# In the last step of a two-layer graph attention kernel, SyncE issues a transfer that ScalarE issued, and ScalarE's copies change order

## The chip, the cores and the metric

One Trainium2 chip, all 8 cores, one program on each. The batch is cut into 8 equal parts and no core talks to another. The metric is the device time of one execution in microseconds, that of the slowest core.

## What is computed

`x` holds 128 graphs of 128 nodes with 512 features, and `adj` is one 128x128 adjacency for all of them. Two layers follow each other; each is masked attention with 8 heads of 64 and a residual with layer norm. Layer 0 has an output projection, layer 1 has none.

```python
# layer 0
x = layernorm(x + attention(x, adj, Wq, bq, Wk, bk, Wv, bv) @ Wo + bo)
# layer 1
x = layernorm(x + attention(x, adj, Wq1, bq1, Wk1, bk1, Wv1, bv1))
# attention: q, k, v = x@W + b per head; scores = q k^T / 8 + mask; softmax; weights @ v
```

## The kernel before

**Tiling.** A core has 16 graphs, in 4 quads of 4 graphs (graph 0 to 3 of a quad; the text counts graphs so). Each quad goes through each layer, which makes 8 steps `s` = 0 to 7; `LAST` is 7. In step `s` the core makes keys, queries and scores of quad-layer `s`, and the attention and the layer norm of the ones before. Products with weights run as three float32r products of high and low parts (L512, L521).

**The last step.** `last_step()` of each engine is written out by hand; each engine works through its list in order and waits on semaphores. `a = LAST - 1` is the quad-layer before the last one ("the old quad"), `LAST` the last ("the last quad").

- **TensorE**: after keys, queries and scores of the last quad and the attention of the old quad come `values(LAST, 0)`, `values(LAST, 1)`, `attend_tokens(LAST, 0)`, `values(LAST, 2)`, `attend_tokens(LAST, 1)`, `attend_tokens(LAST, 2)`, `last_values(0)`, `last_values(1)`, `last_attention(0)`, `last_attention(1)`. L521 are the values, L569 the attention of a graph of the last quad, L579 the two halves of the values of graph 3. `attend_tokens(LAST, b)` waits for two things: for the turned probabilities of graph `b` (`prob_t_in[b]` at its full count, four DMAs) and for its values copied out of PSUM by ScalarE (`v_set`).
- **ScalarE**: softmax's exponentials (L773), the copies of the values (`values_out`, L766, halves at L782), and the end of layer norm of most graphs (`normalise_rows`, L787, which waits for `shift_set` of GpSimd). It also issues `carry_attention(act, a, 2)` and `carry_attention(act, a, 3)`.
- **VectorE**: masks, 32x32 transposes of probabilities (`turn_blocks`, L963) and of the old quad's attention (`turn_attention`, L990), statistics of layer norm (L1009, L1013, L1015), the residual of graphs 0 to 2 of the last quad (L1003), of graph 3 in halves (L1025, L1027) and its last normalisation (L1037). Its order at the end: statistics of the old quad's graphs 0, 1, 2, 3, then graphs 0, 1, 2 and the halves of graph 3 of the last quad.
- **GpSimd**: `normalise_probs` (L1180), the residual of the old quad (`residual1`, L1200, which waits for `at1_in[b]`), the reciprocal root (L1188) and the shift (L1193).
- **SyncE**: a queue of DMA issues, with waits among them. `carry_attention` (L316) moves the turned attention of a graph of the old quad across partitions into `att_lo`; `turn_probs` (L374) does it with the probabilities into `prob_t`; `store_y` (L309) stores a result.

Both helpers issue four DMAs:

```python
def carry_attention(eng, a, b):
    need(eng, sum_set, QB * a + b - 3)
    eng.wait_ge(at1_blocks_set, blocks_before(a, b) + 1)
    for n in range(BLK):
        eng.dma_start(...).then_inc(at1_in[b], 16)
```

`blocks1(b)`, the source, is `x_turned` for graphs 0 and 1, `bo_row` for graph 2 and `bv_row` for graph 3: the tile names tell the graphs apart in the trace. The source of `turn_probs(LAST, b)` is `prob_t` for graph 0, `turned_last` for graph 1 and `prob` for graphs 2 and 3.

Of the kernel before, what the change touches and what calls it, by code (L numbers as in the profile page):

```python
# [47 lines left out]
def adj_resnorm_kernel(nc, x_tok, x_feat, adj, wts, biases, out):  # L48
# [3 lines left out]
    with ExitStack() as ctx:  # L52
# [155 lines left out]
        def need(eng, semaphore, value):  # L208

            if not isinstance(value, int) or value > 0:  # L210
                eng.wait_ge(semaphore, value)
# [16 lines left out]
        def layer_of(quad):  # L228
            return quad // G if 0 <= quad < 2 * G else None

        def v_of(quad, b):
            return v_first[quad % 2] if b == 0 else v_other[b - 1]
# [13 lines left out]
        def value_bank(s, b):  # L246
            return b if s == 0 and b > 0 else END_VALUES.get((s, b), V_BANK[b])
# [20 lines left out]
        def blocks_before(a, b):  # L268

            return QB * (a - G) + b  # L270
# [10 lines left out]
        def res_of(a, b):  # L281

            return (x_raw if a == LAST else x_res)[b][:]

        def blocks1(b):

            return (x1_turned + [bo_row[:], bv1_row[:]])[b]

        def attention_turned(b):

            return att_lo[:, b, :].bitcast(F32).rearrange("p (r c f) -> p r c f", r=BLK, c=NC)

        def turned_of(a, b):

            if a == LAST and b == 1:
                return turned_last[:].rearrange("p (n k) -> p n k", n=BLK)
            if b < 2:
                return prob_t[b + 1][:]
            return prob[b - 2][:].rearrange("p a c n -> p (a c n)").rearrange("p (n k) -> p n k", n=BLK)
# [4 lines left out]
        def store_y(eng, a, b):  # L304
            if a == LAST and b == QB - 1:
                eng.wait_ge(last_ln_set, 1)
            else:
                eng.wait_ge(ln_set, QB * a + b + 1)
            eng.dma_start(out[a - G, b], res_of(a, b)).then_inc(y_out[b], 16)  # L309
# [6 lines that stand above are left out]
                eng.dma_start(attention_turned(b)[:, n].rearrange("p c f -> p (c f)"),  # L316
                              blocks1(b)[n * SQ:(n + 1) * SQ].rearrange("p (n k) -> p n k", n=BLK)
                              ).then_inc(at1_in[b], 16)
# [5 lines left out]
        def _(sp):  # L324
# [7 lines left out]
            def load_next(n, h):  # L332
                sp.dma_start(w_lo[n[0]][:, 2 * h:2 * h + 2, :].bitcast(F32),
                             w_next[n].rearrange("(c p) n -> p c n", p=P)[:, 2 * h:2 * h + 2, :]
                             ).then_inc(w_next_in[n][h], 16)
# [18 lines left out]
            def load_res(a, b):  # L354
                if a == LAST:

                    sp.wait_ge(x_lo_set, X_BEFORE + QB * (LAST + 1))

                elif a > G:
                    sp.wait_ge(y_out[b], 16 * (a - G))  # L360
                elif a > 0:
                    sp.wait_ge(x1_tok_out[b], 16 * a)
                src = x_tok[a, b] if a < G else x1_tok[a - G, b]
                sp.dma_start(res_of(a, b), src).then_inc(last_x_in[b] if a == LAST else x_in[b], 16)

            def turn_probs(a, b):

                need(sp, att_done, QB * a + b - 3)
                if b == 1 or b == 2 and a < LAST:

                    sp.wait_ge(prob_t_in[b - 1], 64 * (a + 1))
                sp.wait_ge(turned_set, 2 * (QB * a + b) + 2)
                for n in range(BLK):
                    sp.dma_start(prob_t[b][:, n], turned_of(a, b)[n * SQ:(n + 1) * SQ]).then_inc(prob_t_in[b], 16)  # L374
# [11 lines left out]
            def finished(f, b):  # L386
                if layer_of(f) == 0:
                    store_x1(f, b)
                else:
                    store_y(sp, f, b)  # L390

            def step(s):
                a, f = s - 1, s - 2
                la, lf = layer_of(a), layer_of(f)
                if la is not None:
                    turn_probs(a, 2)
                if lf is not None:
                    finished(f, 0)
                    finished(f, 1)
                if la is not None:  # L400
                    turn_probs(a, 3)
                if lf is not None:
                    finished(f, 2)
                    finished(f, 3)
                    for b in range(QB):
                        load_res(a, b)
                    if s == LAST - 1:
                        for b in range(QB):
                            load_res(LAST, b)

                if s == G - 1:
                    sp.wait_ge(w_next_out, 16 * 3)
                    sp.wait_ge(k_done, NC * G)
                    for h in range(2):
                        load_next("k1", h)
                    sp.wait_ge(q_done, NC * G)
                    for h in range(2):
                        load_next("q1", h)
                if s == 0:
                    for n in SECOND:  # L420
                        sp.dma_start(w_next[n], wts[n]).then_inc(w_next_out, 16)
                if s == LAST:
                    carry_attention(sp, a, 0)
                    turn_probs(LAST, 0)
                    carry_attention(sp, a, 1)
                    turn_probs(LAST, 1)
                    turn_probs(LAST, 2)
                    turn_probs(LAST, 3)
                    for q in range(a, LAST + 1):
                        for b in range(QB):  # L430
                            store_y(sp, q, b)
                    return

                if s + 2 <= LAST:
                    for b in range(QB):
                        load_raw(s + 2, b, layer_of(s + 2))
                if la == 1:
                    carry_attention(sp, a, 0)
                    carry_attention(sp, a, 1)
                turn_probs(s, 0)  # L440
                turn_probs(s, 1)
                if s == G - 1:
                    sp.wait_ge(v_done, QB * G)
                    for h in range(2):
                        load_next("v1", h)
# [28 lines left out]
            for s in range(2 * G):  # L474
                step(s)
# [255 lines left out]
        def _(act):  # L731
# [30 lines left out]
            def values_out(s, b):  # L762
                act.wait_ge(v_done, QB * s + b + 1)

                need(act, att_done, QB * (s - 1) + b + 1 if b > 0 else QB * (s - 2) + 1)
                act.activation(v_of(s, b)[:], ring[value_bank(s, b)][:], ACT.Copy).then_inc(v_set, 1)  # L766
# [18 lines left out]
            def normalise_rows(a, b):  # L785
                act.wait_ge(shift_set, QB * (a - LAST + 1) + b + 1)
                act.activation(res_of(a, b), res_of(a, b), ACT.Identity, bias=shift[b], scale=rstd[b]  # L787
                               ).then_inc(ln_set, 1)
# [53 lines left out]
            def last_step():  # L842
                a = LAST - 1
                for m in range(NC):
                    keys_out(LAST, m)
                for m in range(NC):
                    queries_out(LAST, m)
                values_out(a, 1)
                exps(LAST, 0)
                exps(LAST, 1)  # L850
                exps(LAST, 2, [0])
                values_out(a, 2)
                exps(LAST, 2, [1])
                values_out(a, 3)
                exps(LAST, 3)
                values_out(LAST, 0)
                carry_attention(act, a, 2)
                carry_attention(act, a, 3)
                values_out(LAST, 1)
                normalise_rows(a, 0)  # L860
                values_out(LAST, 2)
                normalise_rows(a, 1)
                normalise_rows(a, 2)
                normalise_rows(a, 3)
                last_values_out(0)
                last_values_out(1)
                for b in range(QB - 1):
                    normalise_rows(LAST, b)

            for s in range(LAST):  # L870
                step(s)
            last_step()


# [438 lines left out]
```

## Time and profile before

| | us |
|---|---|
| device time, median of 3 (392.36 to 393.11) | 392.36 |
| device time of the profiled execution | 392.23 |
| its span, core 2, the slowest (the others 387.5 to 389.2) | 390.4 |
| TensorE busy in the span | 380.3 (97%) |
| VectorE busy | 247.9 (63%) |
| ScalarE busy | 205.1 (53%) |
| GpSimd busy | 176.1 (45%) |

The times in a trace row are microseconds from the start of the span. PE is TensorE's matmuls, PEld its weight loads, DVE VectorE, ACT ScalarE, POOL GpSimd, SPq and ACTq the DMA issues of SyncE and ScalarE. Issues are not counted as busy. The change touches only the last 30 us of the span, so the views are those of that stretch.

### The profile page before, as it was taken

How to read it: one execution, taken by the hardware profiler on the slowest of the kernel's cores; microseconds unless marked ns; L12 is line 12 of the kernel's file. 1: busy time of each engine (PE TensorE's matmuls, PEld its weight loads, DVE VectorE, ACT ScalarE, POOL GpSimd, SP SyncE). 2: the span in 40 equal slices, each digit the busy share in tenths (PEclk: the TensorE clock that was granted, in tenths of full speed). 3: DMA queues.
4: the chain of work that ended last, by engine and by line, in shares of the span. 5: the costliest groups of instructions: out<-in, count | busy, mean ns of one | idle time of the engine just before them, and what ended most of it. 6: DMA issues, size and time to landing. Idle time of an engine off the chain costs nothing.

```text
span 390.4 us, 7484 instructions; the slowest of 8 cores (387.5 to 390.4 us)
## 1 busy us (share of the span) xinstructions
PE 380.3 (97%) x2490; PEld 322.2 (83%) x2490; DVE 247.9 (63%) x893; ACT 205.1 (53%) x651; POOL 176.1 (45%) x174
## 2 busy tenths in 40 slices
PE   6999999999999999999999999999999999999993
PEld 6988887888888888889888898888888888888883
DVE  3552944384941949708499666792499529829856
ACT  3654963493232951428944269033484339528533
POOL 1150267243855428616209637464057304513573
PEclk9999999999999999999999999999999999999997
DMA  7999974513468043679433683356627671665684
GB/s 193 269 232 211 172 226 103 173 38 73 125 169 248 1 109 80 187 183 304 101 119 88 181 235 94 79 151 151 214 47 169 178 255 36 144 178 182 153 230 163
DMA packets 55191, 60.94 MB, mean 156 GB/s; under 512 B 6464, under 2 KB 39488, under 8 KB 55104
## 3 DMA queue, kind: packets, MB, share of 16 engines
q1 hardware_dynamic: 51168, 58.62, 56.8%
q10 hardware_dynamic: 3984, 1.84, 2.0%
q8 instruction: 20, 0.33, 0.4%
q14 instruction: 19, 0.16, 0.1%
HBM read 27.93 MB, written 15.73 MB: 112 GB/s over the span
## 4 chain that ended last, share of the span: by engine, by line
PE 83%; DMA 4%; SPq 4%; DVE 3%; ACT 2%; ACTq 2%; issue 1%; POOL 1%; POOLq 0%; DVEq 0%
PE ring L512 38%; PE ring L521 31%; PE ring L548 6%; PE ring L559 6%; PE ring L490 2%; SPq L374 2%; DMA prob_t<-prob_t 2%; ACTq L316 2%; ACT prob L773 2%; DMA x_raw<-x_feat 2%; SPq L316 1%; DVE norm L1009 1%; DVE prob L945 1%; DMA prob_t<-prob 1%; DVE x_raw L1003 1%
## 5 line engine op out<-in xcount | busy, mean ns | idle before, releaser
L1180 POOL TENSOR_TENSOR prob<-prob,inv_sum 128x512 f32<-128x512 f32 x64 | 66.9, 1071 | 98.8 <-DVE inv_sum L953 98.8
L945 DVE CUSTOM_DVE_ANT_0 prob<-ring,mask 128x128 f32<-128x128 f32 x256 | 55.3, 286 | 84.6 <-PE ring L548 84.6
L773 ACT ACTIVATE prob<-prob,neg_max 128x128 f32<-128x128 f32 x256 | 99.0, 394 | 11.3 <-DVE neg_max L945 11.3
L753 ACT ACTIVATE k_full<-ring,bk_col 128x512 f32<-128x512 f32 x32 | 37.2, 1212 | 69.2 <-PE ring L512 65.7
L1170 POOL TENSOR_TENSOR xt_lo<-x_raw,xt_hi 128x512 fp32r<-128x512 f32 x30 | 42.1, 1422 | 26.8 <-DVE xt_hi L903 26.8
L759 ACT ACTIVATE q_full<-ring,bq_col 128x512 f32<-128x512 f32 x32 | 22.1, 690 | 57.8 <-PE ring L512 57.8
L512 PE MATMUL ring<-xt_hi,w_hi_q 128*128 128x512 f32 x128 | 50.2, 392 | 0.0
L512 PE MATMUL ring<-xt_hi,w_lo_q 128*128 128x512 f32 x128 | 49.8, 389 | 0.0
L512 PE MATMUL ring<-xt_lo,w_hi_q 128*128 128x512 f32 x128 | 49.8, 389 | 0.0
L773 ACT ACTIVATION_READ_ACCUMULATOR prob<-prob,neg_max 128x1 f32 x256 | 49.6, 194 | 0.0
L521 PE MATMUL ring<-w_hi_v,xt_hi 128*128 128x512 f32 x124 | 49.3, 398 | 0.0
L521 PE MATMUL ring<-w_hi_v,xt_lo 128*128 128x512 f32 x124 | 48.3, 390 | 0.0
L521 PE MATMUL ring<-w_lo_v,xt_hi 128*128 128x512 f32 x124 | 48.3, 389 | 0.0
L512 PE MATMUL ring<-xt_hi,w_hi_k 128*128 128x512 f32 x120 | 46.8, 390 | 0.0
L512 PE MATMUL ring<-xt_lo,w_hi_k 128*128 128x512 f32 x120 | 46.7, 389 | 0.0
L512 PE MATMUL ring<-xt_hi,w_lo_k 128*128 128x512 f32 x120 | 46.7, 389 | 0.0
L1188 POOL TENSOR_TENSOR norm<-norm,minus_half 128x1 f32<-128x1 f32 x32 | 18.2, 569 | 53.1 <-DVE norm L1015 51.4
L548 PEld LDWEIGHTS ring<-k_full,q_full 64*128 64x128 f32 x512 | 29.2, 188 | 2.8 <-issue 2.8
L548 PE MATMUL ring<-k_full,q_full 64*128 64x128 f32 x512 | 30.7, 275 | 0.0
L1175 POOL TENSOR_TENSOR x_res<-x_res,bo_row 128x512 f32<-128x512 f32 x16 | 20.0, 1279 | 22.3 <-DMA x_res<-x_tok 22.3
L512 PEld LDWEIGHTS ring<-xt_hi,w_hi_q 128*128 128x128 f32 x128 | 24.0, 188 | 5.2 <-issue 0.2
L512 PEld LDWEIGHTS ring<-xt_lo,w_hi_q 128*128 128x128 f32 x128 | 24.0, 188 | 5.2 <-issue 0.2
(100 smaller groups left out, 687.8 us busy)
## 6 DMA issues: line engine op xcount, KB each, us to landing
x_raw<-x_feat SPq DMA_DIRECT2D x32, 256.0 KB, 5.8
prob_t<-prob SPq DMA_DIRECT2D x64, 128.0 KB, 2.7
prob_t<-prob_t SPq DMA_DIRECT2D x60, 128.0 KB, 2.7
x_res<-x_tok SPq DMA_DIRECT2D x28, 256.0 KB, 4.9
x_feat<-x_turned SPq DMA_DIRECT2D x64, 64.0 KB, 2.1
x_tok<-x_res SPq DMA_DIRECT2D x16, 256.0 KB, 2.4
out<-x_res SPq DMA_DIRECT2D x12, 256.0 KB, 2.9
att_lo<-x_turned SPq DMA_DIRECT2D x24, 64.0 KB, 2.1
```

The lines of the kernel that those rows point to most:

```text
L512: last = pe.matmul(ring[bank][:], wp[:, c, cols], xp[:, c, :], start=(c == 0 and n == 0), stop=(c == NC - 1 and n == 2))
L521: last = pe.matmul(ring[bank][:], xp, wp[:, c, :], start=(c == 0 and n == 0), stop=(c == NC - 1 and n == 2))
L548: last = pe.matmul(ring[2 * b + e][:, c * NODES:(c + 1) * NODES], q_full[rows, c, tok], k_full[rows, c, tok], start=True, stop=True)
L559: last = pe.matmul(ring[att_bank(a, b)][e * HD:(e + 1) * HD, c * NODES:(c + 1) * NODES], v_of(a, b)[:, h * HD:(h + 1) * HD], by_head(prob_ ...
L753: act.activation(key_columns(m), key_bank_view(s, m), ACT.Identity, bias=bk_col[layer_of(s)][:, m:m + 1]).then_inc(k_set, 1)
L759: act.activation(q_full[:, m, :], ring[m][:], ACT.Identity, bias=bq_col[layer_of(s)][:, m:m + 1]).then_inc(q_set, 1)
L773: last = act.activation(prob[b][:, i, n, :], prob[b][:, i, n, :], ACT.Exp, bias=neg_max[b][:, i, n:n + 1], scale=-1.0, accum_out=row_sum[b ...
L945: last = dve.tensor_tensor_reduce(prob[b][:, i, n, :], score_bank(b, i)[:, n, :], mask[layer][:], -SCALE, BIG, ALU.add, ALU.min, neg_max[b ...
L1170: pool.tensor_tensor(features(xt_lo[s % 2], b), raw_view(raw), features(xt_hi[s % 2], b).bitcast(F32), ALU.subtract).then_inc(x_lo_set, 1)
L1175: pool.tensor_tensor(x_res[b][:], x_res[b][:], bo_row[:], ALU.add).then_inc(x_res_set, 1)
L1180: pool.tensor_tensor(prob[b][:, i], prob[b][:, i], inv_sum[b][:, i, :].unsqueeze(2).to_broadcast([P, NC, NODES]), ALU.mult).then_inc(norm_ ...
L1188: pool.tensor_tensor(rstd[b], var_eps[b], minus_half[:], ALU.pow).then_inc(rstd_set, 1)
```

## The change

SyncE issues the transfer of graph 3's turned attention between those of graph 1's turned attention and graph 1's probabilities. ScalarE no longer issues it. ScalarE also normalises the old quad's graph 1 ahead of the copy of the last quad's values of graph 2, and no longer behind it.

```diff
@@ SyncE, step(s), s == LAST
                     carry_attention(sp, a, 0)
                     turn_probs(LAST, 0)
                     carry_attention(sp, a, 1)
+                    carry_attention(sp, a, 3)
                     turn_probs(LAST, 1)
                     turn_probs(LAST, 2)
                     turn_probs(LAST, 3)
@@ ScalarE, last_step()
                 values_out(LAST, 0)
                 carry_attention(act, a, 2)
-                carry_attention(act, a, 3)
                 values_out(LAST, 1)
                 normalise_rows(a, 0)
+                normalise_rows(a, 1)
                 values_out(LAST, 2)
-                normalise_rows(a, 1)
                 normalise_rows(a, 2)
                 normalise_rows(a, 3)
                 last_values_out(0)
```

## Rows read from the trace of the kernel before

**Rows 1.** Cores view, with span and mean granted TensorE clock of each core.

```profile
core 2: 390.4 us, clock 0.994
core 1: 389.2 us, clock 0.992
```

**Rows 2.** Timeline of ScalarE: start, duration, line, operation, tiles, idle before it.

```profile
366.93 0.60 ACT L766 ACTIVATE v_first<-ring 128x512 f32<-128x512 f32 x1 [1.14 <-PE ring L521]
366.99 3.24 ACTq L316 DMA_DIRECT2D att_lo<-bo_row  x4
370.33 4.00 ACTq L316 DMA_DIRECT2D att_lo<-bv_row  x4
374.43 0.60 ACT L766 ACTIVATE v_other<-ring 128x512 f32<-128x512 f32 x1 [6.91 <-issue]
374.93 0.80 ACT L787 ACTIVATE x_res<-x_res,shift,norm 128x512 f32<-128x512 f32 x1
375.63 0.58 ACT L766 ACTIVATE v_other<-ring 128x512 f32<-128x512 f32 x1
```

**Rows 3.** Timeline of TensorE, same columns: last values, attention of graphs 1 and 2, last attention.

```profile
369.22 0.39 PE L521 MATMUL ring<-w_hi_v,xt_lo 128*128 128x512 f32 x1
...
374.27 0.39 PE L521 MATMUL ring<-w_hi_v,xt_lo 128*128 128x512 f32 x1
375.17 4.06 PE L569 MATMUL ring<-v_other,prob_t 128*64 128x64 f32 x64 [0.52 <-ACT v_other L766]
379.16 0.39 PE L579 MATMUL ring<-w_hi_v,xt_hi 128*128 128x256 f32 x1
...
382.22 2.14 PE L569 MATMUL ring<-v_other,prob_t 128*64 128x64 f32 x32
```

**Rows 4.** Timeline of GpSimd around the old quad's residuals.

```profile
373.33 1.30 POOL L1200 TENSOR_TENSOR x_res<-att_lo,x_res 128x512 f32<-128x512 f32 x1
374.58 0.55 POOL L1188 TENSOR_TENSOR norm<-norm,minus_half 128x1 f32<-128x1 f32 x1
375.23 0.27 POOL L1193 TENSOR_SCALAR shift<-norm 128x1 f32<-128x1 f32 x1
377.00 1.28 POOL L1200 TENSOR_TENSOR x_res<-att_lo,x_res 128x512 f32<-128x512 f32 x1 [1.50 <-DMA att_lo<-bv_row]
```

**Rows 5.** Timeline of VectorE to the end of the kernel.

```profile
378.31 0.69 DVE L1009 BATCH_NORM_STATS2 norm<-x_res 128x6 f32<-128x512 f32 x1 [2.55 <-POOL x_res L1200]
379.33 0.69 DVE L1003 TENSOR_TENSOR x_raw<-ring,x_raw 128x512 f32<-128x512 f32 x1
384.58 0.42 DVE L1025 TENSOR_TENSOR x_raw<-ring,x_raw 128x256 f32<-128x256 f32 x1
385.39 0.41 DVE L1025 TENSOR_TENSOR x_raw<-ring,x_raw 128x256 f32<-128x256 f32 x1
387.35 0.55 DVE L1037 TENSOR_SCALAR x_raw<-x_raw,norm 128x512 f32<-128x512 f32 x1 [0.67 <-POOL norm L1188]
```

**Rows 6.** Timeline of SyncE's DMA issues, one step earlier and in the tail.

```profile
347.85 3.05 SPq L374 DMA_DIRECT2D prob_t<-prob  x4
...
362.46 2.49 SPq L374 DMA_DIRECT2D prob_t<-prob_t  x4
365.05 2.50 SPq L316 DMA_DIRECT2D att_lo<-x_turned  x4
367.66 2.59 SPq L374 DMA_DIRECT2D prob_t<-turned_last  x4
370.35 6.72 SPq L374 DMA_DIRECT2D prob_t<-prob  x8
```

**Rows 7.** The same, cut at single issues: fourth of graph 2, fourth of graph 3.

```profile
373.21 1.12 SPq L374 DMA_DIRECT2D prob_t<-prob  x1
376.46 0.60 SPq L374 DMA_DIRECT2D prob_t<-prob  x1
```

**Rows 8.** DMA view, fourth issues: KB, us to landing; probabilities 0, 2, 3, attention 2.

```profile
prob_t<-prob_t SPq DMA_DIRECT2D x1, 128.0 KB, 2.8
prob_t<-prob SPq DMA_DIRECT2D x1, 128.0 KB, 3.5
prob_t<-prob SPq DMA_DIRECT2D x1, 128.0 KB, 2.8
att_lo<-bo_row ACTq DMA_DIRECT2D x1, 64.0 KB, 4.0
```

**Rows 9.** Core 7: fourth issue for graph 2's probabilities, and TensorE's weight loads waiting for it.

```profile
372.34 0.59 SPq L374 DMA_DIRECT2D prob_t<-prob  x1
375.43 2.00 PEld L569 LDWEIGHTS ring<-v_other,prob_t 128*64 128x64 f32 x32 [0.26 <-DMA prob_t<-prob]
```

## The prediction

> **What bounds the kernel now.** TensorE is busy for 97% of the span (table above), but the change adds and removes no matmul. What can move is the order of waits in the last 25 us, so I read the cores view first and then that stretch engine by engine. Core 2 sets the time, 1.2 us above the next one [rows 1], and all rows below but one group are its own. The reader should hold three tracks side by side.
>
> *ScalarE* copies graph 0's values at 366.93 and then issues eight DMAs, for graph 2's attention (3.24 us) and for graph 3's (4.00 us). Only then, at 374.43, comes the copy of graph 1's values [rows 2], though TensorE had made them by 369.6 (369.22 + 0.39) [rows 3].
>
> *TensorE* ends the values of graph 2 at 374.66 (374.27 + 0.39) and stands 0.52 us until that copy is done. From 375.17 on it has no gap. Two graphs' attention takes 4.06 us, so graph 2's begins at 375.17 + 2.03 = 377.20. The half values start at 379.16, the last attention at 382.22, and it ends at 384.36 [rows 3].
>
> *VectorE* is the one whose wait ends last. GpSimd's residual of the old quad's graph 3 waits 1.50 us for the DMAs that ScalarE issued last, and starts at 377.00 [rows 4]. VectorE's statistics of that graph wait for it until 378.31 and from there VectorE is busy without a gap: 1.02 us for this graph, then three times 1.75 us for graphs 0 to 2, which is 384.58, and the halves of graph 3 at 384.58 and 385.39 [rows 5]. The second half's input was ready at 384.36 on TensorE. So the end is VectorE's, and TensorE is 385.39 - 384.36 = 1.03 us ahead of it.
>
> **The change part by part.**
>
> *ScalarE loses four issues.* It has issued graph 2's by about 370.3 and copies graph 1's values at 370.3 where it did at 374.43 [rows 2]. The copy takes 0.60 us, so it is done at 370.9, long before 374.66 when TensorE is free. The wait of 0.52 us for ScalarE is gone; what TensorE waits for next are the probabilities.
>
> *VectorE and GpSimd.* SyncE now issues graph 3's attention behind graph 1's, from 367.66 to 370.25 (the place and length of the group that stands there now [rows 6]). Its fourth issue starts at 369.6, and even with the 4.0 us that graph 2's took beside it [rows 8] it is in by 373.7, and GpSimd is not free for it before the shift of graph 1 ends at 375.50 (375.23 + 0.27) [rows 4]. The residual starts at 375.55 in place of 377.00: 1.45 us earlier. The statistics follow at 376.86, graphs 0 to 2 of the last quad are done at 384.58 - 1.45 = 383.13, and VectorE would be able to take the halves from there. It is no longer the bound if TensorE is later than that.
>
> *SyncE gets four issues, ahead of three groups of probabilities.* This is the price. A group of four issues, with ScalarE quiet, takes 2.49 to 2.59 us and the next begins 0.1 us later [rows 6]. At 2.55 + 0.1 each, graph 3's attention starts at 367.66, graph 1's probabilities at 370.35, graph 2's at 373.0 and graph 3's at 375.65. Before they started at 367.66, 370.35 and about 374.4 [rows 6, 7]. So graph 2's moves by 2.65 us at its start, but its four issues had stretched to about 4 us while ScalarE issued too: the fourth started at 373.21 [rows 7]. Now the fourth starts 1.95 us after the first, at 374.95. That is 1.74 us later, and not 2.65.
>
> *When graph 2's probabilities land.* The row of the fourth issue says 3.5 us in the crowded stretch and 2.8 us for the same transfer when SyncE issues alone, graph 0's and graph 3's [rows 8]. Such a landing is counted from the start of the issue: on core 7, 372.34 [rows 9] plus the 3.0 us of its transfer is 375.34, and TensorE, which stood there for it, goes on at 375.43. Before, on core 2: 373.21 + 3.5 = 376.7, half a microsecond ahead of 377.20. After: 374.95 + 2.8 = 377.75, and TensorE starts at about 377.8. I take 2.8 and the short issues, because the new stretch has SyncE alone from 370.3 on; the rows nearest to it are those of graph 3, which also follow another group directly. Bounds: the shortest issues (2.49, so 1.87 us to the fourth) and 2.8 us give 367.66 + 2 x 2.59 + 1.87 + 2.8 = 377.5; issues as in the slowest group that SyncE issued by itself (3.05 us [rows 6]) and the crowded 3.5 us [rows 8] give 370.35 + 3.15 + 2.3 + 3.5 = 379.3.
>
> *Graph 1's probabilities* land at 370.35 + 1.95 + 2.8 = 375.1, so TensorE starts their attention at 375.2, as before (375.17), only with another cause. It ends at 377.2, and then it stands for graph 2's until 377.8. Net slip: 0.6 us. The half values, 3.06 us, and the last attention, 2.14 us [rows 3], are queued behind and slip with it: the last attention ends at 384.36 + 0.6 = 384.96.
>
> *Graph 3's probabilities* land at 375.65 + 1.95 + 2.8 = 380.4, before they are needed at 382.8. No cost; the cover is 2.4 us. The stores of the old quad, which stand behind it in SyncE's queue, begin about 1.1 us later (378.2 for 377.1), and the last of them must be out by about 386; no cost.
>
> *ScalarE's swap.* The old quad's graph 1 is normalised when its shift is there, 375.50, and the copy of graph 2's values follows 0.70 us behind it: it starts at 376.2 for 375.63, and is done at 376.8 [rows 2, 4]. TensorE wants it at 377.8, so it costs nothing, with 1.0 us of cover. If the probabilities came early, this copy would be late next, at 376.9.
>
> **Sum.** The second half's residual on VectorE starts at max(383.13 + 0.81, 384.96 + 0.04) = 385.0 for 385.39. After it nothing changes: the statistics, the root, the last normalisation and the last store. The gain is 0.4 us. The profiled execution had 392.23 us for a span of 390.4, 1.8 us around it; 0.4 less is 391.8. The median of the runs is 0.13 above that execution, which makes 392.0 us.
>
> *A rule beside it.* TensorE waits for issues here, since four of them take 2.5 us and the data land 2.8 us after the last [rows 6, 8]. The Trainium skill, "DMA: Bandwidth & Descriptors", section "Issuing engines are not separate DMA queues", has it that transfers of several engines run interleaved on the same 16 DMA engines, and that to start them from several at once saves only issue time, which it calls usually small relative to the DMA. By that rule the move costs little on SyncE; it speaks for the first rival below. By the rows the issue time of the group is as long as the landing, which is why the sum goes by issues.
>
> **The rivals.**
>
> 1. *The transfers end when the DMA engines have done the work, whoever issues.* The work ahead of graph 2's probabilities is the same before and after: attention of graphs 2 and 3, probabilities of graph 1. Then they land at about 376.7 as now. TensorE would go through graph 1 at 374.7 and start graph 2 when ScalarE's swapped copy is done, 376.9, which is 0.3 us ahead of before. The last attention ends at 384.06, VectorE takes it at 384.1: a gain of 1.3 us, 391.1 us. For it: the issues stretched when both queues issued [rows 6, 7]. Against: in the quiet rows the issue alone takes 2.5 us a group, and the fourth can't start before about 374.7, so a landing of 2.0 us would be needed, below each row of this transfer.
>
> 2. *SyncE's queue becomes the bound (slower).* Three groups of 512 KB follow each other without a pause, and no such run of three is in the trace. If issues stretch and landings stay crowded, graph 2's probabilities land at 379.3 and TensorE starts at 379.4: 2.2 us later than now. The last attention ends at 386.56, VectorE goes at 386.6 for 385.39: 1.2 us slower, 393.6 us. It decides from a landing of 377.20 + 1.03 = 378.2 on: up to there the change gains, behind it each tenth is a tenth lost. For it: the slow group at 347.85 [rows 6] and an issue of 1.12 us [rows 7]. Against: that long issue ended with ScalarE's last one, and the group behind it was quick at once.
>
> 3. *It changes nothing at the end*, since another core, which has less slip, sets the time, or TensorE's slip of 0.6 is really 1.0: 392.4 us.
>
> **How the numbers follow.** The forecast has 0.5, rival 1 0.2, rival 2 0.15, rival 3 0.15. Two tenths of a per cent are 0.78 us, about what a measurement of this kernel can tell from no change. The forecast's own range is 391.6 (landing at 377.5 gives a gain of 0.7) to 392.5. The range that holds 8 in 10 reaches to rival 1's time and half way to rival 2's: 391.0 to 393.2. Faster by over 0.2%: rival 1 and a fifth of the forecast, whose fast end lies near that line, 0.30. Slower by over 0.2%: most of rival 2, 0.13. Within: 0.57.
>
> **What the profile after would show.** Right: ScalarE's copy of graph 1's values near 370.3; GpSimd's residual of graph 3 without a wait for a DMA; TensorE's idle time ahead of L569 put down to prob_t, 0.5 us before graph 1 and again about 0.6 before graph 2; VectorE with a gap ahead of the halves of graph 3, L1025, waiting for TensorE. Wrong: no gap before graph 2's attention (rival 1), or SyncE's groups of over 2.8 us and a gap of over 1 us there (rival 2). The forecast falls if the fourth issue of graph 2's probabilities isn't near 375, or if its landing isn't near 2.8.

## The result and the profile after

The changed kernel took **394.85 us** (median of 7 runs, 393.38 to 395.57) and the kernel before, beside it, 392.59 us (7 runs, 392.36 to 393.70). The ratio over all these runs is 1.0044 (that of the two medians alone would be 1.0058), 95% interval 1.0029 to 1.0059: **slower by 0.4%**. The forecast was 392.0 us and its range ended at 393.2. In a later set of runs the same kernel gave 393.77 us beside 392.58 (ratio 1.0035, 1.0020 to 1.0051). In the later sets a few executions ran slow, at a granted clock near 0.8 or 0.9 on some cores; the ratios and mean spans below leave these out.

The cores view of the profile after (span, mean granted TensorE clock) answers to [rows 1]:

```profile
core 0: 391.5 us, clock 0.985
core 2: 388.8 us, clock 0.999
core 5: 392.7 us, clock 0.984
```

Two things in it were not in the prediction: the cores now differ by 4.2 us (2.9 before), and cores with a long span tend to have a low clock. The profile shows core 5, and that core's rows can't be laid on core 2's of before without a common mark. The mark is ScalarE's copy of `v_first`. These are its first and last ones on core 2 and on core 5, in ScalarE's timeline after:

```profile
33.82 0.60 ACT L767 ACTIVATE v_first<-ring 128x512 f32<-128x512 f32 x1 [2.09 <-PE ring L522]
365.13 0.60 ACT L767 ACTIVATE v_first<-ring 128x512 f32<-128x512 f32 x1 [1.14 <-PE ring L522]
36.92 0.60 ACT L767 ACTIVATE v_first<-ring 128x512 f32<-128x512 f32 x1 [2.09 <-PE ring L522]
368.23 0.60 ACT L767 ACTIVATE v_first<-ring 128x512 f32<-128x512 f32 x1 [1.14 <-PE ring L522]
```

Both cores need 331.31 us from the first copy to the last. All eight do within 0.1 us, before and after. What differs between cores and executions up to there lies in the first 34 us (core 5 is 3.1 us behind core 2), and no part of the change is there. So below I count times from the last `v_first` copy, as "tail" times: before, core 2's copy was at 366.93 [rows 2] and its tail was 23.47 us. In the eight cores the tail was 22.8 to 23.8 us before, mean 23.36, and 23.5 to 25.7 after, mean 24.24.

**TensorE**, core 5 after, timeline (start, us, line, operation, idle before it), which answers to [rows 3]. L569 has become L570, L579 L580:

```profile
376.89 2.15 PE L570 MATMUL ring<-v_other,prob_t 128*64 128x64 f32 x32 [0.94 <-DMA prob_t<-turned_last]
379.57 2.19 PE L570 MATMUL ring<-v_other,prob_t 128*64 128x64 f32 x32 [0.52 <-DMA prob_t<-prob]
381.69 0.58 PE L580 MATMUL ring<-w_hi_v,xt_hi 128*128 128x256 f32 x1
382.07 0.41 PE L580 MATMUL ring<-w_lo_v,xt_hi 128*128 128x256 f32 x1
...
383.31 0.28 PE L580 MATMUL ring<-w_lo_v,xt_hi 128*128 128x256 f32 x1
383.43 0.28 PE L580 MATMUL ring<-w_hi_v,xt_lo 128*128 128x256 f32 x1
...
385.42 2.14 PE L570 MATMUL ring<-v_other,prob_t 128*64 128x64 f32 x32
```

The two stands are there, both put down to `prob_t`, as forecast. What follows was not: the half values start one every 0.21 us at first and one every 0.12 us later. In windows of 2 us of the same core the clock is the ninth value, behind the engines (1.00 is 2.4 GHz, 0.50 is 1.2 GHz):

```profile
376.00:378.00 2.00, 1.10 (x18) 1.11 (x20) 0.93 (x4) 1.29 (x2) 1.90 (x4) 1.00 0.84 218
378.00:380.00 2.00, 1.48 (x26) 1.35 (x24) 1.90 (x5) 0.97 (x2) 1.26 (x4) 0.95 0.84 202
380.00:382.00 2.00, 2.00 (x31) 1.89 (x30) 1.86 (x6) 0.66 (x1) 0.81 (x2) 0.50 0.93 267
382.00:384.00 2.00, 2.00 (x13) 2.00 (x13) 1.86 (x6) 0.00 (x0) 0.81 (x2) 0.69 0.98 376
```

A *stand* is here a time in which TensorE waits idle. Behind the two stands the granted clock fell from 1.00 to 0.50 and came back while the half values ran. Core 2 of the same execution stood as well, 0.67 and 0.56 us, and kept its clock:

```profile
376.26 2.14 PE L570 MATMUL ring<-v_other,prob_t 128*64 128x64 f32 x32 [0.56 <-DMA prob_t<-prob]
378.33 0.39 PE L580 MATMUL ring<-w_hi_v,xt_hi 128*128 128x256 f32 x1
...
381.39 2.14 PE L570 MATMUL ring<-v_other,prob_t 128*64 128x64 f32 x32
```

From the first half product to the start of the last it took 2.85 us on cores 2, 3 and 4, which is also what all cores took before, and 3.12, 3.43, 3.52, 3.69 and 4.46 us on cores 1, 7, 5, 6 and 0. The last attention starts 16.2 us into the tail on the three and 16.85 to 18.3 us on the five. Before, no core's granted clock falls in the tail until TensorE has ended its work.

**SyncE**, core 5, timeline, with one issue cut out of the second row (answers to [rows 6, 7]):

```profile
368.69 2.44 SPq L316 DMA_DIRECT2D att_lo<-bv_row  x4
371.25 3.46 SPq L374 DMA_DIRECT2D prob_t<-turned_last  x4
374.80 4.99 SPq L374 DMA_DIRECT2D prob_t<-prob  x8
...
372.46 1.61 SPq L374 DMA_DIRECT2D prob_t<-turned_last  x1
```

Graph 3's attention and the eight issues of graphs 2 and 3 are as quick as I took them, 2.44 and 2.5 us a group. Graph 1's group isn't: one issue of 1.61 us stretches it to 3.46 (3.1 to 3.85 on the eight cores).

**GpSimd, VectorE**, core 5 (answers to [rows 4, 5]):

```profile
376.40 1.27 POOL L1200 TENSOR_TENSOR x_res<-att_lo,x_res 128x512 f32<-128x512 f32 x1
...
377.71 0.69 DVE L1009 BATCH_NORM_STATS2 norm<-x_res 128x6 f32<-128x512 f32 x1 [1.00 <-POOL x_res L1200]
...
386.72 0.42 DVE L1025 TENSOR_TENSOR x_raw<-ring,x_raw 128x256 f32<-128x256 f32 x1 [2.66 <-PE ring L570]
...
387.61 0.42 DVE L1025 TENSOR_TENSOR x_raw<-ring,x_raw 128x256 f32<-128x256 f32 x1
```

The residual of graph 3 waits for no transfer, and its statistics start 9.48 us into the tail where it was 11.38: VectorE gained 1.9 us, and then stood 2.66 us for TensorE.

### The profile page after: what moved, and what is told of

It is laid out like the page before. It is cut to its first block, busy times and chain, and to the rows that moved or that the text cites. A ratio compares the mean times of both kernels' runs of the same rounds, so it can differ in the third digit from the quotient of the medians.

```text
span 392.7 us, 7484 instructions; the slowest of 8 cores (388.5 to 392.7 us)
## 1 busy us (share of the span) xinstructions
PE 380.3 (97%) x2490; PEld 322.0 (82%) x2490; DVE 248.8 (63%) x893; ACT 205.5 (52%) x651; POOL 177.0 (45%) x174
## 4 chain that ended last, share of the span: by engine, by line
PE 79%; DVE 5%; DMA 4%; SPq 4%; issue 3%; POOL 2%; ACT 2%; POOLq 0%; DVEq 0%
PE ring L513 37%; PE ring L522 29%; PE ring L549 6%; PE ring L560 5%; PE ring L491 2%; SPq L374 2%; DMA x_raw<-x_feat 2%; DMA prob_t<-prob_t 2%; ACT prob L774 2%; DVE prob L945 1%; POOL x_res L1200 1%; SPq L316 1%; DVE norm L1009 1%; DMA prob_t<-prob 1%; POOL prob L1180 1%
## 5 line engine op out<-in xcount | busy, mean ns | idle before, releaser
L774 ACT ACTIVATE prob<-prob,neg_max 128x128 f32<-128x128 f32 x256 | 98.9, 393 | 11.3 <-DVE neg_max L945 11.3
L1188 POOL TENSOR_TENSOR norm<-norm,minus_half 128x1 f32<-128x1 f32 x32 | 19.1, 598 | 53.7 <-DVE norm L1015 49.2
```

The lines of the kernel that those rows point to most:

```text
L774: last = act.activation(prob[b][:, i, n, :], prob[b][:, i, n, :], ACT.Exp, bias=neg_max[b][:, i, n:n + 1], scale=-1.0, accum_out=row_sum[b ...
L1188: pool.tensor_tensor(rstd[b], var_eps[b], minus_half[:], ALU.pow).then_inc(rstd_set, 1)
```

## The experiments

Since the first 34 us differ by up to 4 us from core to core, I give besides the time the **mean span**: the mean of the eight core spans, averaged over the executions, against that of the kernel before beside it (388.70, 388.74 and 388.83 us in the three sets, each with a standard error of 0.05; the others 0.04 to 0.12). The times in the second column are medians.

| kernel | us | ratio, 95% interval | mean span against before |
|---|---|---|---|
| changed, again | 393.77 | 1.0035 (1.0020 to 1.0051) | +1.16 |
| ScalarE's swap undone | 393.27 | 1.0029 (1.0013 to 1.0045) | +0.95 |
| stands alone, in the kernel before | 393.76 | 1.0032 (1.0015 to 1.0049) | +1.16 |
| changed, six products in the stands | 393.72 | 1.0020 (1.0006 to 1.0035) | +0.92 |
| changed, four products in the stands | 393.04 | 1.0014 (0.9995 to 1.0032) | +0.37 |
| before, copy ahead of the transfer | 392.63 | 1.0002 (0.9988 to 1.0017) | +0.12 |
| changed, transfer behind graph 1's | 394.13 | 1.0044 (1.0026 to 1.0063) | +1.94 |
| before, ScalarE's transfers early | 391.59 | 0.9977 (0.9961 to 0.9993) | -0.93 |
| the same, graph 2's values first | 391.53 | 0.9979 (0.9963 to 0.9994) | -1.02 |
| changed, both halves in the stands | 391.71 | 0.9985 (0.9974 to 0.9996) | -0.31 |
| changed, one half in the first stand | 391.43 | 0.9974 (0.9958 to 0.9990) | -1.05 |

### The changed kernel again

> The changed kernel unchanged, beside the ones that it is compared with. Within a core the time from 34 us to the last copy of v_first is the same in all profiles (331.3 us), and only the first 34 us differ between cores and executions by up to 4 us, so I compare the mean over the eight core spans as well as the time. If the loss is all in the tail, the mean span is 0.9 us over before (the mean of the tails of the first profile: 24.24 for 23.36), about 389.6, and the time 1 to 2 us over before; if something ahead of the tail was changed too, the mean span is 1.9 us over before as in the first runs (390.6).

The mean span is 389.90 us, 1.16 over before; it was 390.62 in the first seven runs. The 0.7 us more of the first runs didn't come again. In the one of them that was profiled they lie ahead of the tail: the mark stands at 366.15 us in the mean of its eight cores, for 365.39 before and 365.48 in this profile. As the stretch from the first `v_first` copy to the last takes 331.3 us in all of them, they were lost in the first 34 us, where the change touches nothing; why stays open. In this profile the half values took 3.56 to 4.48 us on four cores and 2.85 on the other four, and the tail's mean was 24.34.

### Is it the stands, without any DMA moved?

```diff
 (kernel before, TensorE)
                 values(LAST, 2)
+                pe.wait_ge(eps_set, QB * a + 3)
                 attend_tokens(LAST, 1)
+                pe.wait_ge(sum_set, QB * a + 4)
                 attend_tokens(LAST, 2)
```

> The kernel before, with two waits more on TensorE and no DMA, no copy and no order changed: ahead of the attention of the last quad's graph 1 it also waits for VectorE's third statistics of the old quad, ahead of graph 2's for GpSimd's last residual of the old quad. By the timeline of before it then stands about 1.2 us and 0.4 us, as the changed kernel does. Theory A (the clock): in the changed kernel five cores of eight fell from a granted clock of 1.0 to 0.5 behind those two stands, and lost 0.6 to 2.2 us by it; then the same happens here with no DMA moved, some cores show 0.5 behind the second stand, and the time is 1 to 2 us over before, 393.6 to 394.8. Theory B (the transfers): the loss is in the late landings; then this kernel shows the pure delay only, the last attention ends 0.25 us later than VectorE wants it, 392.8, and the clock stays at 1.0 up to the last attention.

TensorE's timeline on core 0, then windows of that core:

```profile
377.13 4.12 PE L569 MATMUL ring<-v_other,prob_t 128*64 128x64 f32 x64 [2.13 <-DVE norm L1017]
381.18 0.58 PE L579 MATMUL ring<-w_hi_v,xt_hi 128*128 128x256 f32 x1
381.56 0.41 PE L579 MATMUL ring<-w_lo_v,xt_hi 128*128 128x256 f32 x1
```

```profile
377.00:381.00 4.00, 3.87 (x64) 3.87 (x64) 2.72 (x9) 2.16 (x3) 2.73 (x5) 0.78 0.87 266
381.00:383.00 2.00, 2.00 (x15) 1.89 (x13) 1.90 (x6) 0.13 (x1) 0.94 (x3) 0.59 0.58 218
```

The same fall with the same 0.21 us per product, and no transfer moved: the stands cause it. It lengthened the half values on four cores of eight (3.39 to 3.49 us). On a fifth, core 4, the clock fell too, but came back before the half values, and its two attentions took 4.00 us, no more than at the full clock (4.06 [rows 3]). The ninth value again:

```profile
376.00:378.00 2.00, 2.00 (x40) 2.00 (x36) 1.90 (x5) 0.93 (x2) 1.31 (x4) 0.50 0.92 320
```

So what a fall costs depends on the work that it meets: the 256-column products took 0.21 us for 0.12, the 64-column ones no more than before. The experiment shows that stands bring the fall, and not what it is worth. VectorE's event came later on most cores than I had read from core 2, so that the first stand was 0.84 to 2.34 us and not 1.2. The longer half values are 0.3 us in the mean of the eight cores, while the mean tail grew by 0.94 us: the larger part of this kernel's 1.16 us is the delay.

### Take the idle time away and leave the landings

```diff
 (changed kernel, TensorE; ring[5] is free, nobody reads it)
                 values(LAST, 2)
+                pe.wait_ge(at1_blocks_set, blocks_before(a, 3) + 1)
+                filler(4)
                 attend_tokens(LAST, 1)
+                filler(2)
                 attend_tokens(LAST, 2)
 ...
+            def filler(count):
+                hi = xt_hi[LAST % 2]
+                for n in range(count):
+                    pe.matmul(ring[5][:], hi[:, 0, 0:P], w_hi["v"][:, 0, :], start=True, stop=True)
```

> The changed kernel with six products more on TensorE, whose result nobody reads (a free PSUM bank): four ahead of graph 1's attention (4 x 0.23 us) and two ahead of graph 2's, in the time in which TensorE stood for the probabilities. Theory A: the clock stays at 1.0 on all cores up to the last attention, the tail from ScalarE's last v_first copy to the end of the core is 23.5 to 23.8 us on all eight as on the three cores that kept their clock, and the time is back near before, 392.2 to 393.0. Theory B: the landings are as late as in the changed kernel, the products can only delay, 394.8 or above.

The clock part held: half values 2.85 us on all eight cores. The time did not come back, as I had expected it to: +0.92 us. On five cores the last attention started 16.5 us into the tail, 0.2 later than on the changed kernel's three; on the others the probabilities came late and the products were queued on top. Core 6:

```profile
372.98 1.07 PE L674 MATMUL ring<-w_hi_v,xt_hi 128*128 128x512 f32 x4
375.14 2.14 PE L570 MATMUL ring<-v_other,prob_t 128*64 128x64 f32 x32 [1.09 <-DMA prob_t<-turned_last]
```

So six were too many, and the run doesn't weigh the clock. The next takes `filler(3)` and `filler(1)`:

> The changed kernel with four products more on TensorE whose result nobody reads: three ahead of graph 1's attention (0.68 us) and one ahead of graph 2's (0.23 us). They fit into the shortest stands that the changed kernel showed (0.67 and 0.20 us), so unlike six they delay nothing, and TensorE stands for what is left, up to 0.6 us. If the clock is a part of the loss by itself, the half values take 2.85 us on all cores and not 3.3 to 4.5, and the mean span falls from 1.16 us over before to about 0.5 over. If only the late landings count, it stays at 1.16.

TensorE on core 2, the slowest, and a window of it:

```profile
374.86 0.84 PE L674 MATMUL ring<-w_hi_v,xt_hi 128*128 128x512 f32 x3
375.78 2.16 PE L570 MATMUL ring<-v_other,prob_t 128*64 128x64 f32 x32
377.87 0.49 PE L674 MATMUL ring<-w_hi_v,xt_hi 128*128 128x512 f32 x1
378.51 2.15 PE L570 MATMUL ring<-v_other,prob_t 128*64 128x64 f32 x32
```

```profile
380.00:383.00 3.00, 3.00 (x32) 2.93 (x31) 2.79 (x8) 0.39 (x1) 1.33 (x4) 1.00 1.00 363
```

Half values 2.85 us on all cores, tail 23.32 to 23.77 us, and the mean span falls from +1.16 to +0.37. Four products that compute nothing take 0.8 us out of the kernel (standard error 0.15). Most of it is the clock: in the two profiles of the changed kernel the half values took 0.50 and 0.59 us more than 2.85 in the mean of the eight cores. They also start 0.15 us earlier here. The 0.37 us that is left I put down to the delay, which no run took away by itself.

### Does ScalarE's swap cost anything?

```diff
 (changed kernel, ScalarE)
                 normalise_rows(a, 0)
-                normalise_rows(a, 1)
                 values_out(LAST, 2)
+                normalise_rows(a, 1)
```

> The changed kernel with ScalarE's swap undone (the old quad's graph 1 is normalised behind the copy of graph 2's values, as before); the moved transfer stays. By my step the swap costs nothing (1.0 us of cover before graph 2's probabilities land): same time and same falls of the clock as the changed kernel run beside it, within 0.3 us of mean span. If the swap is part of the loss, this one lies 0.5 us or more below it.

0.95 against 1.16 us, each with a standard error of about 0.1: the difference of 0.2 is within what these runs tell. The loss lies in the moved transfer.

### Who ended last before?

```diff
 (kernel before, ScalarE)
                 carry_attention(act, a, 2)
-                carry_attention(act, a, 3)
                 values_out(LAST, 1)
+                carry_attention(act, a, 3)
```

> The kernel before with one line moved: ScalarE copies graph 1's values between its two transfers and not behind both. No transfer changes its queue. It takes away TensorE's stand of 0.52 us without SyncE's price. TensorE alone gains: but VectorE set the end before, from GpSimd's residual of graph 3, whose transfer starts 0.1 us later. By my reading of who ends last: no change, mean span 388.7 to 388.8, time within 0.3 us of before. If TensorE sets the end, 0.5 us faster.

Nothing, 1.0002. Before, TensorE started graph 1 at 8.24 to 8.29 us of the tail on four cores, behind the stand for the copy; here it starts at 7.66 to 7.70 on six cores, and on the other two it stands 0.30 and 0.50 us for the probabilities instead. VectorE still waits for GpSimd's residual of graph 3, 2.65 us on core 4, the slowest. One line each of the two timelines:

```profile
373.74 4.27 PE L569 MATMUL ring<-v_other,prob_t 128*64 128x64 f32 x64
...
377.38 0.69 DVE L1009 BATCH_NORM_STATS2 norm<-x_res 128x6 f32<-128x512 f32 x1 [2.65 <-POOL x_res L1200]
```

The reading of who bounds the kernel before holds. The two profiles say it more sharply: on each of the eight cores, before and here, VectorE's last residual starts 8.4 us behind the start of GpSimd's residual of graph 3 (on core 2 before, 385.39 behind 377.00 [rows 4, 5]), wherever TensorE is. In the profile of the changed kernel it is 10.1 to 11.7 us.

### One stand in place of two

```diff
 (changed kernel, SyncE)
                     carry_attention(sp, a, 1)
-                    carry_attention(sp, a, 3)
                     turn_probs(LAST, 1)
+                    carry_attention(sp, a, 3)
                     turn_probs(LAST, 2)
```

> The changed kernel with graph 3's attention behind graph 1's probabilities on SyncE and no longer ahead of them. In the changed kernel one issue of SyncE took 1.4 to 1.6 us for 0.6, the third or fourth of graph 1's group; at the same time the trace has a transfer on an instruction queue. If that belongs to a place in SyncE's program (the 11th or 12th issue from the first of graph 1's attention), it now falls on the third or fourth issue of graph 3's attention, graph 1's probabilities land in time and TensorE stands once, about 1.2 us, ahead of graph 2. If it comes from crowding of the DMA engines, the long issue is elsewhere or spread. With one stand in place of two: same delay of graph 2, so mean span as the changed kernel's undisturbed cores (+0.1) if the clock survives one stand of 1.2 us, and +0.9 or more if not.

Graph 1's attention starts in time on nearly all cores, and the whole delay stands ahead of graph 2's. Core 5:

```profile
378.42 2.19 PE L570 MATMUL ring<-v_other,prob_t 128*64 128x64 f32 x32 [1.10 <-DMA prob_t<-prob]
380.54 0.58 PE L580 MATMUL ring<-w_hi_v,xt_hi 128*128 128x256 f32 x1
380.92 0.41 PE L580 MATMUL ring<-w_lo_v,xt_hi 128*128 128x256 f32 x1
```

Stands of 1.1 to 2.0 us there cost seven cores of eight their clock, with half values of 3.3 to 4.55 us; the eighth stood 1.49 us and kept it. This kernel has the longest mean span of the table. The long issue of SyncE moved to graph 3's attention: on core 0 the twelfth issue, at 372.50, took 1.18 us for 0.6. In the changed kernel it was the eleventh (core 5) or twelfth (core 2, 1.35 us). By these two kernels alone that fits a place in SyncE's program; the last section has a run that speaks against it.

### Versions that should win

Whether the clock costs or the delay, TensorE must not stand. First, ScalarE's transfers start earlier and SyncE is left alone:

```diff
 (kernel before, ScalarE)
-                values_out(LAST, 0)
                 carry_attention(act, a, 2)
+                values_out(LAST, 0)
                 carry_attention(act, a, 3)
```

> The kernel before, where ScalarE issues graph 2's attention ahead of the copy of graph 0's values (it stands 1.1 us for TensorE there) and graph 3's behind it; SyncE as before. Both transfers start about 1.1 us earlier, the copy of graph 0's values is done at about 369.1 where TensorE wants it at 369.5, that of graph 1's comes at about 371.3. Both theories: no stand of TensorE over 0.3 us, so no fall of the clock, GpSimd's residual of graph 3 starts without a wait, 1.4 us earlier, and the second half's residual on VectorE starts about 1.2 us earlier than before: 391.2 to 391.6. If the landings of the probabilities stretch by it, as the queue of the DMA engines is then fuller, TensorE stands up to 1 us and it is 392 to 394.

391.59 us, ratio 0.9977, mean span -0.93 us. ScalarE on core 7, then GpSimd's residual of graph 3, which waits for nothing:

```profile
367.85 0.60 ACT L766 ACTIVATE v_first<-ring 128x512 f32<-128x512 f32 x1 [1.80 <-PE ring L521]
367.93 3.09 ACTq L316 DMA_DIRECT2D att_lo<-bv_row  x4
...
375.39 1.29 POOL L1200 TENSOR_TENSOR x_res<-att_lo,x_res 128x512 f32<-128x512 f32 x1
```

Here the mark itself, the `v_first` copy, comes 0.5 to 1.0 us later, so this kernel is compared by its spans. Putting TensorE's values of graph 2 ahead of graph 0's attention besides:

```diff
 (against the kernel of the run above, TensorE)
-                attend_tokens(LAST, 0)
                 values(LAST, 2)
+                attend_tokens(LAST, 0)
                 attend_tokens(LAST, 1)
```

> The kernel before with ScalarE's transfer of graph 2's attention ahead of the copy of graph 0's values (as in the run that was 0.9 us under before in mean span), and graph 2's values ahead of graph 0's attention on TensorE. There the attention of graph 0 started 0.4 us late, as the copy waited for four issues; with 2.7 us of other work ahead of it that is gone. TensorE should stand nowhere: mean span 1.3 us under before, 0.4 us under that run, time 391.0 to 391.3. If the landing of graph 2's probabilities is the next bound, TensorE stands for it and the gain stays at 0.9 us.

No more gain than that, -1.02 us. As the second case of the expectation had it, TensorE now reaches graph 2's attention before the probabilities do, on three of the cores. On core 2 it stood 0.90 us for them and lost the clock again; the granted clock is again the ninth value:

```profile
375.00 2.14 PE L569 MATMUL ring<-v_other,prob_t 128*64 128x64 f32 x32 [0.90 <-DMA prob_t<-prob]
```

```profile
377.00:379.00 2.00, 2.00 (x14) 1.94 (x11) 1.90 (x6) 0.10 (x1) 0.97 (x3) 0.60 1.03 392
```

Second, the changed kernel with TensorE's own later work in its stands:

```diff
 (changed kernel, TensorE)
                 values(LAST, 2)
+                pe.wait_ge(v_set, QB * LAST + 1)
+                pe.wait_ge(at1_blocks_set, blocks_before(a, 2) + 1)
+                last_values(0)
                 attend_tokens(LAST, 1)
+                last_values(1)
                 attend_tokens(LAST, 2)
-                pe.wait_ge(v_set, QB * LAST + 1)
-                pe.wait_ge(at1_blocks_set, blocks_before(a, 2) + 1)
-                last_values(0)
-                last_values(1)
```

> The changed kernel with TensorE's own work put into its two stands: the first half of graph 3's values runs ahead of graph 1's attention and the second half ahead of graph 2's (1.5 us each, no work added). Theory A: no stand, no fall of the clock, and the gaps of 1.2 to 1.5 us are gone as well; the last attention ends 1.4 us earlier than on the changed kernel's undisturbed cores, VectorE (free 1.45 us earlier than before) takes it at once: about 1.3 us under before, 391.3. Theory B with late landings alone gives the same order of gain, but from 394.85: 393.4.

391.71 us, -0.31 us of mean span where 1.3 was expected. In its profile all eight tails are 22.53 to 22.70 us, 0.7 under before; why the mean span shows less than that isn't known. Graph 2's attention is now the last work but one on TensorE, and VectorE has its residual and statistics still to do: its halves are 0.80 us apart, as before, which is VectorE's own pace. With only the first half moved:

```diff
 (against the kernel of the run above, TensorE)
                 attend_tokens(LAST, 1)
-                last_values(1)
                 attend_tokens(LAST, 2)
+                last_values(1)
```

> The changed kernel where TensorE works through the first half of graph 3's values (1.5 us) in its first stand, ahead of graph 1's attention; the second half stays behind graph 2's. Counted from the last copy of v_first: attention of graph 1 at 9.1 us, graph 2's at about 11.3 when its probabilities land, the last attention from 14.8 to 17.0, VectorE's last residual at 17.0 for 18.46 before. No stand over 0.3 us, no fall of the clock. Mean span 1.2 to 1.4 us under before, time 391.0 to 391.5. If it stays at or over before, the late transfer was not what the changed kernel lost by.

The lowest time of the table, though level within the noise with the two versions that issue ScalarE's transfers early: 391.43 us, ratio 0.9974 (0.9958 to 0.9990), mean span -1.05 us for the 1.2 to 1.4 expected. TensorE's timeline on core 3, the slowest:

```profile
376.10 4.06 PE L570 MATMUL ring<-v_other,prob_t 128*64 128x64 f32 x64
...
381.72 2.14 PE L570 MATMUL ring<-v_other,prob_t 128*64 128x64 f32 x32
```

The first half of the values (1.5 us) has eaten the stands, and the last attention starts 14.7 us into the tail for 15.25 before on the same core. So the moved transfer together with this order gains 1 us: TensorE has something to do in the meantime.

## Why the prediction was wrong

- **Who bounds the kernel before**: right. The run that took the wait for the copy away gained nothing (ratio 1.0002).
- **ScalarE loses four issues**: right. Core 5 copied graph 1's values at 370.95, 2.7 us into the tail, as soon as TensorE had made them.
- **VectorE and GpSimd**: right, and a little better than forecast. GpSimd's residual of graph 3 started 8.2 us into the tail (forecast 375.55, which is 8.6), with no wait.
- **SyncE's four issues**: the term was too small. The groups take 2.55 us as I took them, but one issue in graph 1's group took 1.61 us on core 5 and 1.35 on core 2, and the group was stretched on all eight. I had such issues in the rows (1.12 us [rows 7]) and put them down to ScalarE issuing beside it; here ScalarE was silent. So TensorE started graph 1 at 8.4 to 9.1 us of the tail (forecast 8.3) and graph 2 at 11.1 to 11.5 (forecast 10.9), and the slip up to the half values was 1.0 us on cores 2 and 3, which kept their clock, for the 0.6 of the sum (1.4 on core 4, which had no stand before). The landing of 2.8 us was right: 2.9 for the fourth issue on core 5.
- **"No cost" of the swap and of the later stores**: the swap's holds within 0.2 us (0.95 for 1.16). The stores weren't tried by themselves.
- **The step that failed**: "The half values, 3.06 us, and the last attention, 2.14 us, are queued behind and slip with it." They don't only slip. The granted clock fell to 0.50 on five cores of eight in one profile and four in the other, and the half values took up to 4.5 us for 2.85. The sum took their time from rows at the full clock. On core 2, which kept it, VectorE's last residual started 18.46 us into the tail, as before: the extra slip of 0.4 us took just the 0.4 us that the sum had as its gain. That the end stayed where it was there is no success of the sum, which had it 0.4 us earlier. Core 4, which kept its clock too and had no stand before, ended 0.5 us later in its tail than before, and over all cores 0.37 us of mean span is left with the four products. The other 0.8 us of the 1.16 went with the four products, and most of it is the clock. The 0.7 us more of the first seven runs was no step of the sum: in their profile it lies in the first 34 us.
- **The rivals**: rival 1 (landings set by the work of the DMA engines) is out; graph 2's probabilities landed 1.3 us later (11.2 us into the tail for 9.9, mean of eight cores), not as before. The Trainium skill's sentence on issue time ("DMA: Bandwidth & Descriptors", "Issuing engines are not separate DMA queues"), that it is usually small relative to the DMA, does not fit this place: one issue of 0.6 us is small beside its landing of 2.9, but four queue up ahead of the last landing, and the group's issue took 2.5 to 3.5 us. Rival 2 named the right sign and SyncE's queue, but gave the loss to a landing at 379.3, which is 12.4 us into the tail; it was 11.1 to 11.5, about the break-even of 11.3 that I had worked out for it. It also said that no run of three such groups was in the trace, though probabilities 1 to 3 follow each other there without a pause [rows 6]. Rival 3 had the slip of 1.0 us, which came, and from it no change; that holds on core 2 and not for the time. No rival had the clock.
- **One core for eight**: the sum followed core 2. The time is that of the slowest of eight, whose starts differ by up to 4 us and of which four or five, not the same ones each time, lost 0.3 to 1.6 us by the clock. A loss that strikes some of the cores comes out larger in the maximum.

## What to carry to other kernels

In this kernel a stand of TensorE of about a microsecond wasn't priced by its own length: the work behind it could run at half the clock. So when a change makes TensorE wait longer and still seems to leave it ahead of the bound, look for other work to put into the wait. When a transfer is moved onto a busy queue, look first for later work of the waiting engine that needs nothing from that queue; here 1.5 us of it turned a loss of 1.2 us of mean span into a gain of 1.0. And where the first part of a program scatters between cores, count from a mark inside each core and compare mean spans: the slowest core's time hides effects of half a microsecond.

## What the runs showed of the hardware

- **The clock.** A fall from 1.00 to 0.50 came behind stands of 0.20 to 1.34 us with 2.2 us of attention between them (changed kernel), behind one of 1.10 us and behind one of 0.90 us. Where the first stand of the changed kernel was 1.19 or 1.34 us (cores 0 and 1), the clock fell before the second. It did not come behind the single stand of 0.52 us before, nor with four or six products in the stands. The length of a stand doesn't decide by itself: in the kernel before with the waits added, core 5 stood 2.34 us and kept its clock, and in the second profile of the changed kernel core 5 stood 1.08 and 0.38 us and kept it, core 6 stood 0.58 and 0.49 us and lost it. The Trainium skill, "TensorE: Matmul & The Clock Gate", Part 1, ties the rate to how busy TensorE has been recently and lists two rates. These rows agree on the two; what decides it on a given core isn't shown here.
- **A long issue beside an instruction transfer.** q8 is a queue that moves instructions. The DMA view of core 5 after, from 372.0 to 372.5, when SyncE's issue of 1.61 us began at 372.46:

```profile
q8 instruction: 1, 0.02, 16.9%
```

  Core 7 of the kernel before had SyncE's eleventh issue of that stretch at 370.73, also with a packet of this queue between 370.5 and 371.0:

```profile
370.73 1.56 SPq L374 DMA_DIRECT2D prob_t<-prob  x1
```

  The Trainium skill, "Runtime: NRT & Kernel Launch", section "Instruction fetch mechanics", has each sequencer fetch its program in blocks by a DMA queue of its own. A packet of q8 of this kind lies beside the ninth to fourteenth issue on every core of every profile, and nearly always that is a long one. Which engine the block was for is not in the trace, but two runs tell SyncE and TensorE apart: the kernel with ScalarE's transfers early, and the same with TensorE's values of graph 2 moved ahead. Their lists for SyncE are the same. Core 5 of each:

```profile
372.60 1.07 SPq L374 DMA_DIRECT2D prob_t<-prob  x1
373.60 1.24 SPq L374 DMA_DIRECT2D prob_t<-prob  x1
```

  In the first it is the eleventh issue, in the second the thirteenth. On the eight cores the packet went from 4.0 to 5.0 us behind the mark to 5.8 to 6.8, and from 19 to 21 issues before the end of SyncE's list to 15 to 18. TensorE had 132 to 137 weight loads left in the one and 121 to 137 in the other. So the packet goes with a place in TensorE's program rather than in SyncE's. Why an issue of SyncE is long beside it isn't shown.
